# Score matmuls on 32-row slices, two heads alternating between two PSUM banks

## Chip, cores and metric

The kernel runs on one core of a Trainium2 chip. The metric is the device time of one execution, in microseconds; the median of several runs is compared.

## What is computed

A gated cross-attention block, then a gated feed-forward block, in float32 precision, for x of shape (2, 2048, 512), a context of (2, 128, 512), 16 heads of 32 channels and a hidden width of 2048:

```python
def attn(x, kv, padding_mask, ...):
    q = (layer_norm(x) @ w_q)                  # 16 heads x 32
    k, v = layer_norm(kv) @ w_kv               # 128 keys
    s = einsum('bhqd,bhkd->bhqk', q, k) * HEAD_DIM ** -0.5
    s = where(mask == 0, -1e9, s)
    return (softmax(s) @ v) @ w_proj + b_proj

x = x + tanh(g_xattn[0]) * attn(_layernorm(x), ctx, mask, ...)
x = x + tanh(g_ffn[0]) * ffn(_layernorm(x), ...)   # silu(h @ w1 + b1) @ w2 + b2, w dequantised
```

## The kernel before

The work has two halves, `attention` and `feed_forward`. The attention half handles 8 chunks of 512 tokens. Within a chunk there are four **units**, one for each group of HG = 4 heads (128 channels), 32 units in all. A value of float32 precision is carried as a rounded part and a rest (`_hi`, `_lo`, both of 4-byte type F32R), and a product is three matmuls: hi x hi, hi x lo, lo x hi.

For each unit the kernel makes queries (`queries`, 12 matmuls into `ps_qm`); a rough score matmul for each of the four token tiles (`scores_for_max`, L440, banks `ps_max0/1`), from which DVE takes each head's maximum per token (`take_max`, L746, into `maxima`); then TensorE transposes the maxima (`turn_maxima`, L451) into four rows of `ps_qm`, which ACT copies to `max_row` (L654). `scores` then computes head j, keys on partitions, 512 tokens, in one of two banks (`ps_s[j % 2]`): three matmuls for the product, and a fourth (L465) that subtracts the row of maxima with `minus_row`, a matrix of -1 in row j. The keys `k_hi[:, b, m, j, :]` have 128 rows of which all but the head's 32 are zero, so the matmul runs over 128 rows. ACT takes the exponential twice from the bank, in float32 and 16 bits (L635, L637), DVE (heads 0, 1) and POOL (heads 2, 3) form the rest `p_lo` (L769, L958). `weighted_values` (L479, L483) multiplies with values and ones, each head into its own 32 output partitions, that is with 32-column slices. DVE inverts the sums (L753) and normalises (L761). `project` multiplies a token tile of the result with the projection weights, in two halves of six matmuls. `turn_x` transposes the chunk after next.

The order on TensorE is written out in `step`: rough scores of unit k+1 around the queries of k+2, `turn_x`, the weighted values of k-1, the turned maxima of k+1, scores of heads 0 and 1 of unit k, half of the projection of tile k-5, scores of heads 2 and 3, the other half. Engines are tied by counting semaphores; `after(engine, semaphore, n)` waits for the n-th event, and an engine doesn't pass a wait. Head j of a unit waits for `p_hi_ready` of head j-2 (its bank is free then): count HG*v + j - 1. Units 0 to 4 have no projection yet. The first eight units are unrolled, the middle 16 run as a hardware loop, the last eight are unrolled again.

Of the kernel before, what the change touches and what calls it, by code (L numbers as in the profile page):

```python
# [26 lines left out]
F32 = mybir.dt.float32  # L27
# [8 lines left out]
P = 128  # L36
HEAD = 32
HG = P // HEAD
# [5 lines left out]
def after(eng, semaphore, count):  # L44

    if not isinstance(count, int) or count > 0:
        eng.wait_ge(semaphore, count)  # L47


def build(nc, x, ctx, mask, g_xattn, g_ffn, w_q, w_kv, w_proj, b_proj, g_x, b_x, g_kv, b_kv,  # L50
          ln_gamma, ln_beta, fc1_q, fc1_scales, fc1_bias, fc2_q, fc2_scales, fc2_bias, out):
    B, S, D = x.shape
    KEYS = ctx.shape[1]
# [3 lines left out]
    TT = CHUNK // P  # L57
# [5 lines left out]
    rows = "b (c t p) d -> b c t p d"  # L63
# [8 lines left out]
    with ExitStack() as whole:  # L72
        def sb(name, shape, dt, scope=whole):
            return scope.enter_context(nc.sbuf_tensor(name, shape, dt))


        ident = sb("ident", [P, P], F32)
# [19 lines left out]

        fill_col = sb("fill_col", [P, B], F32)
        ones16 = sb("ones16", [P, HEAD], BF16)
        maxima = [sb(f"maxima{n}", [P, TT, HG], F32) for n in range(2)]  # L100

# [87 lines left out]
        with ExitStack() as attn:  # L191
            def ab(name, shape, dt):
                return sb(name, shape, dt, attn)
# [4 lines left out]
            minus_row = ab("minus_row", [P, HG, KEYS], F32R)  # L198
# [3 lines left out]
            k_hi, k_lo = (ab(n, [P, B, KB, HG, KEYS], F32R) for n in ("k_hi", "k_lo"))  # L202
            bp_rows = ab("bp_rows", [P, D], F32)
            max_row = [ab(f"max_row{n}", [P, CHUNK], F32R) for n in range(2)]
# [19 lines left out]
def attention(nc, env):  # L224
# [9 lines left out]
    g = env.get  # L234
# [4 lines left out]
         "max_row", "ident", "expo", "gx_c", "bx_c", "gkv_c", "bkv_c", "x_chunks", "x_tiles", "x1_tiles", "ctx", "mask",  # L239
         "cols", "gates", "half_gate", "b2_rows"))  # L240
    B, D, KB, FB, TT, KEYS, NCHUNK, SCALE = (g(n) for n in ("B", "D", "KB", "FB", "TT", "KEYS", "NCHUNK", "SCALE"))
    maxima = g("maxima")
    (x_in, x_norm, xt_f, xt_hi, xt_lo, stats, mean_var, ln_a, ln_r1, ln_b, ln_c, ln_r2, ln_s2, ln_r, u_scale, lng_c, lnb_c,
     x1_chunks) = (g(n) for n in ("x_in", "x_norm", "xt_f", "xt_hi", "xt_lo", "stats", "mean_var", "ln_a", "ln_r1", "ln_b",
                                  "ln_c", "ln_r2", "ln_s2", "ln_r", "u_scale", "lng_c", "lnb_c", "x1_chunks"))
# [8 lines left out]
    with ExitStack() as scope:  # L254
        def sb(name, shape, dt):
            return scope.enter_context(nc.sbuf_tensor(name, shape, dt))
# [5 lines left out]
        q_hi = [sb(f"q_hi{n}", [P, CHUNK], F32R) for n in range(4)]  # L262
        q_lo = [sb(f"q_lo{n}", [P, CHUNK], F32R) for n in range(4)]
# [30 lines left out]
        o_lo = [sb(f"o_lo{n}", [P, KB, CHUNK], F32R) for n in range(2)]  # L294
        x_res = [sb(f"x_res{n}", [P, D], F32) for n in range(2)]
        x1_out = [sb(f"x1_out{n}", [P, D], F32) for n in range(2)]

        def psum(name):
            return scope.enter_context(nc.psum_tensor(name, [P, 512], F32))

        ps_max = [psum("ps_max0"), psum("ps_max1")]
        ps_s = [psum("ps_s0"), psum("ps_s1")]
        ps_o, ps_den = psum("ps_o"), psum("ps_den")
        ps_qm = psum("ps_qm")
# [27 lines left out]
        def real(i, k, n):  # L332

            return not isinstance(i, int) or 0 <= PER * i + k < n
# [84 lines left out]
        def _(pe):  # L419
            def queries(i, k, blocks):  # L420

                v, c, m = PER * i + k, (k // KB) % 2, k % KB
                if 0 in blocks:
                    after(pe, xt_hi_ready, KB * (2 * i + k // KB + 1))
                    after(pe, xt_lo_ready, KB * (2 * i + k // KB + 1))
                    after(pe, q_f_ready, v)
                    after(pe, max_row_ready, v - 1)
                block = slice(m * P, (m + 1) * P)
                last = split_product(nc, ps_qm[:, :], [(wq_hi[:, n, block], wq_lo[:, n, block]) for n in range(KB)],
                                     [(xt_hi[c][:, n, :], xt_lo[c][:, n, :]) for n in range(KB)], blocks)  # L430
                if KB - 1 in blocks:
                    last.then_inc(q_done, 1)

            def scores_for_max(i, k, tiles):

                v, b, m = PER * i + k, (k // KB) % 2, k % KB
                after(pe, q_hi_ready, v + 1)
                for t in tiles:
                    after(pe, max_taken, TT * v + t - 1)
                    nc.tensor.matmul(ps_max[t % 2][:, :], q_hi[k % 4][:, t * P:(t + 1) * P],  # L440
                                     k_hi[:, b, m, :, :].rearrange("p j n -> p (j n)"),
                                     start=True, stop=True).then_inc(max_done, 1)

            def turn_maxima(i, k):
                v = PER * i + k
                after(pe, max_taken, TT * (v + 1))

                after(pe, q_f_ready, v + 2 if real(i, k + 1, UNITS) else v + 1)
                after(pe, max_row_ready, v)
                for t in range(TT):  # L450
                    last = nc.tensor.transpose(ps_qm[0:HG, t * P:(t + 1) * P], maxima[k % 2][:, t, :], ident[:, :])  # L451
                last.then_inc(max_turned, 1)

            def scores(i, k, j):

                v, b, m = PER * i + k, (k // KB) % 2, k % KB
                if j == 0:
                    after(pe, q_lo_ready, v + 1)
                    after(pe, max_row_ready, v + 1)
                after(pe, p_hi_ready, HG * v + j - 1)  # L460
                to = ps_s[j % 2][:, :]
                nc.tensor.matmul(to, k_hi[:, b, m, j, :], q_hi[k % 4][:, :], start=True, stop=False)
                nc.tensor.matmul(to, k_hi[:, b, m, j, :], q_lo[k % 4][:, :], start=False, stop=False)
                nc.tensor.matmul(to, k_lo[:, b, m, j, :], q_hi[k % 4][:, :], start=False, stop=False)
                nc.tensor.matmul(to, minus_row[:, j, :], max_row[k % 2][:, :], start=False, stop=True).then_inc(s_done, 1)  # L465

            def weighted_values(i, k):

# [46 lines left out]
            def step(i, k):  # L515


                first, second = range(KB // 2), range(KB // 2, KB)
                if real(i, k + 1, UNITS):
                    scores_for_max(i, k + 1, (0, 1))  # L520
                if real(i, k + 2, UNITS):
                    queries(i, k + 2, first)
                if real(i, k + 1, UNITS):
                    scores_for_max(i, k + 1, (2, 3))
                if real(i, k + 2, UNITS):
                    queries(i, k + 2, second)
                if real(i, k + AHEAD, UNITS + KB):
                    turn_x(i, k + AHEAD)
                if real(i, k - 1, UNITS):
                    weighted_values(i, k - 1)  # L530
                if real(i, k + 1, UNITS):
                    turn_maxima(i, k + 1)
                if real(i, k, UNITS):
                    scores(i, k, 0)
                    scores(i, k, 1)
                if real(i, k - 5, UNITS) and not real(i, k - 5 + KB, UNITS):
                    if k % 2:
                        for blocks in (first, second):
                            project(i, k - 5, blocks)
                            project(i, k - 4, blocks)  # L540
                    return
                if real(i, k - 5, UNITS):
                    project(i, k - 5, first)
                if real(i, k, UNITS):
                    scores(i, k, 2)
                    scores(i, k, 3)
                if real(i, k - 5, UNITS):
                    project(i, k - 5, second)

# [67 lines left out]
        def _(act):  # L617
# [32 lines left out]
            def take_maxima(i, k):  # L650
                v = PER * i + k
                after(act, max_turned, v + 1)
                after(act, s_done, HG * (v - 1))
                nc.scalar.copy(max_row[k % 2][0:HG, :], ps_qm[0:HG, :]).then_inc(max_row_ready, 1)  # L654

            def outputs_hi(i, k):
                v, c, m = PER * i + k, (k // KB) % 2, k % KB
# [82 lines left out]
        def _(dve):  # L740
            def take_max(i, k, tiles):
                v = PER * i + k
                after(dve, max_turned, v - 1)
                for t in tiles:
                    after(dve, max_done, TT * v + t + 1)
                    nc.vector.reduce_max(maxima[k % 2][:, t, :], ps_max[t % 2][:, :].rearrange("p (j n) -> p j n", j=HG),  # L746
                                         AX.X).then_inc(max_taken, 1)

            def invert_sums(i, k):
# [174 lines left out]
        def _(pool):  # L924
# [97 lines left out]
                nc.gpsimd.tensor_tensor(ctx_r[:, :], var_eps[:, :], expo[:, 0, 0:B], ALU.pow).then_inc(ctx_rstd, 1)  # L1022

            def maxima_constants():
                nc.gpsimd.memset(max_row[0][:, :].bitcast(F32), 0.0)
                nc.gpsimd.memset(max_row[1][:, :].bitcast(F32), 0.0)
                link(nc.gpsimd.memset(minus_f[:, :, :], 0.0))
                link(nc.gpsimd.affine_select(out=minus_f[:, :, :], in_=minus_f[:, :, :], compare_op=ALU.not_equal,
                                             fill=-1.0, base=0, pattern=[[-1, HG], [0, KEYS]], channel_multiplier=1))
                nc.gpsimd.tensor_copy(minus_row[:, :, :], minus_f[:, :, :]).then_inc(minus_ready, 1)  # L1030

            def query_weights_lo():
# [334 lines left out]
```

## Time and profile before

| | |
|---|---|
| median of 3 runs | 1220.83 us (1220.67 to 1221.43) |
| span of the profiled execution | 1219.2 us |
| TensorE matmul busy | 1164.7 us, 96% |
| DVE busy | 675.6 us, 55% |
| ACT busy | 413.7 us, 34% |
| POOL busy | 385.3 us, 32% |
| attention half | to about 485 us |
| mean granted TensorE clock | 0.992 |

The span is that of one profiled execution, first to last instruction. PE is TensorE's matmuls, PEld its weight loads, which overlap them. A matmul's recorded duration (0.39 us for 512 columns) holds its way through the array; in a dense sequence the distance between starts is what it costs.

### The profile page before, as it was taken

The page shows a single profiled execution, that of the slowest core. Times are in us where ns is not written, and L with a number is a line of the kernel's source. Part 1 is how long each engine was busy: PE and PEld are TensorE (multiplying, and loading weights), DVE is VectorE, ACT ScalarE, POOL GpSimd, SP SyncE. Part 2 cuts the span into 40 slices and gives each one's busy share as a digit, 9 for nine tenths or more (in the row PEclk, how much of TensorE's full clock was granted, in tenths as well). Part 3 has the DMA queues.
Part 4 walks back from the last instruction along what each step waited for, and adds up shares of the span by engine and source line. Part 5 has one row for each costly group of instructions (what it writes and reads, how often), then busy time and mean ns, then how long its engine had stood idle before and what let it go on. Part 6 is the DMA issues. An engine that isn't in the chain of part 4 may idle for free.

```text
span 1219.2 us, 16062 instructions
## 1 busy us (share of the span) xinstructions
PE 1164.7 (96%) x5817; PEld 912.6 (75%) x5817; DVE 675.6 (55%) x953; ACT 413.7 (34%) x650; POOL 385.3 (32%) x381
## 2 busy tenths in 40 slices
PE   5588999999999997899999999999999999999998
PEld 3355777777776765688888888888888888888887
DVE  6778877877779576777445235235235235245222
ACT  3476666666665662333111111111112111111110
POOL 5554765766657555220112012012012012012000
PEclk9899999999999999999999999999999999999999
DMA  7110022121221135930200200100100200200000
GB/s 246 35 53 1 19 87 70 51 72 34 86 69 36 52 104 164 306 151 1 70 1 1 69 1 1 69 2 0 69 0 0 69 0 1 69 1 1 35 1 35
DMA packets 32377, 64.89 MB, mean 53 GB/s; under 512 B 2456, under 2 KB 2624, under 8 KB 31808
## 3 DMA queue, kind: packets, MB, share of 16 engines
q1 hardware_dynamic: 31560, 63.98, 15.9%
q8 instruction: 36, 0.59, 0.2%
q10 hardware_dynamic: 760, 0.14, 0.1%
q14 instruction: 21, 0.17, 0.1%
HBM read 47.34 MB, written 16.78 MB: 53 GB/s over the span
## 4 chain that ended last, share of the span: by engine, by line
PE 59%; DVE 1%; issue 0%; ACT 0%; DVEq 0%
PE ps_y L220 10%; PE ps_y L219 10%; PE ps_z L1185 10%; PE ps_z L1187 10%; PE ps_z L1186 10%; PE ps_y L218 10%; PE ps_h L1199 1%; DVE x_in L1305 0%; DVE x L1268 0%; DVE y_hi L1245 0%; DVE w_lo L176 0%; DVE w_f L170 0%; ACT w_hi L161 0%; DVE y_lo L1247 0%; DVEq L47 0%
## 5 line engine op out<-in xcount | busy, mean ns | idle before, releaser
L1245 DVE CAST y_hi<-y_f 128x512 fp32r<-128x512 f32 x128 | 63.2, 494 | 391.6 <-ACT y_f L1220 391.6
L1220 ACT ACTIVATE y_f<-ps_y,cols 128x512 f32<-128x512 f32 x128 | 87.9, 687 | 552.9 <-PE ps_y L220 552.9
L1185 PE MATMUL ps_z<-w_hi,y_hi 128*128 128x512 f32 x512 | 203.3, 397 | 3.0 <-DVE w_lo L176 3.0
L218 PE MATMUL ps_y<-xt_hi,w_hi 128*128 128x512 f32 x512 | 202.0, 395 | 2.3 <-PEq L254 2.3
L220 PE MATMUL ps_y<-xt_hi,w_lo 128*128 128x512 f32 x512 | 203.4, 397 | 0.0
L219 PE MATMUL ps_y<-xt_lo,w_hi 128*128 128x512 f32 x512 | 202.9, 396 | 0.0
L1187 PE MATMUL ps_z<-w_hi,y_lo 128*128 128x512 f32 x512 | 200.7, 392 | 0.0
L1186 PE MATMUL ps_z<-w_lo,y_hi 128*128 128x512 f32 x512 | 200.4, 391 | 0.0
L753 DVE RECIPROCAL inv_den<-ps_den 128x512 f32<-128x512 f32 x32 | 107.1, 3348 | 47.0 <-PE ps_den L483 47.0
L218 PEld LDWEIGHTS ps_y<-xt_hi,w_hi 128*128 128x128 f32 x512 | 96.2, 188 | 25.4 <-issue 2.7
L1185 PEld LDWEIGHTS ps_z<-w_hi,y_hi 128*128 128x128 f32 x512 | 96.5, 189 | 23.8 <-DVE w_lo L176 3.4
L219 PEld LDWEIGHTS ps_y<-xt_lo,w_hi 128*128 128x128 f32 x512 | 96.6, 189 | 22.7
L220 PEld LDWEIGHTS ps_y<-xt_hi,w_lo 128*128 128x128 f32 x512 | 96.2, 188 | 22.5
L1186 PEld LDWEIGHTS ps_z<-w_lo,y_hi 128*128 128x128 f32 x512 | 96.7, 189 | 20.9
L1187 PEld LDWEIGHTS ps_z<-w_hi,y_lo 128*128 128x128 f32 x512 | 96.5, 188 | 21.1
L746 DVE TENSOR_REDUCE maxima<-ps_max 128x4 f32<-128x512 f32 x128 | 82.2, 683 | 41.9 <-PE ps_max L440 41.6
L958 POOL TENSOR_TENSOR p_lo<-p_f,p_hi 128x512 f16<-128x512 f32 x64 | 78.5, 1238 | 80.7 <-ACT p_hi L637 80.7
L635 ACT ACTIVATE p_f<-ps_s,fill_col 128x512 f32<-128x512 f32 x128 | 88.3, 690 | 34.8 <-PE ps_s L465 34.1
L1247 DVE TENSOR_TENSOR y_lo<-y_f,y_hi 128x512 fp32r<-128x512 f32 x128 | 96.4, 753 | 4.4
L637 ACT ACTIVATE p_hi<-ps_s,fill_col 128x512 f16<-128x512 f32 x128 | 87.9, 687 | 0.0
L1323 POOL TENSOR_TENSOR ln_a<-x_mean_var,eps 128x4 f32<-128x4 f32 x7 | 1.5, 215 | 273.1 <-DVE x_mean_var L1290 273.1
L1341 POOL TENSOR_TENSOR x<-x,b_rows 128x512 f32<-128x512 f32 x16 | 26.3, 1670 | 153.3 <-DVE x L1305 153.3
(172 smaller groups left out, 1863.9 us busy)
## 6 DMA issues: line engine op xcount, KB each, us to landing
x_in<-in_x SPq DMA_DIRECT2D x8, 1024.0 KB, 6.4
x_res<-in_x SPq DMA_DIRECT2D x32, 256.0 KB, 2.9
x_dram<-x_out SPq DMA_DIRECT2D x32, 256.0 KB, 3.1
q_raw<-in_L_ffn_fc_q SPq DMA_DIRECT2D x8, 1024.0 KB, 14.8
s_raw<-in_L_ffn_fc_scales SPq DMA_DIRECT2D x8, 1024.0 KB, 16.1
x_in<-x_dram SPq DMA_DIRECT2D x4, 1024.0 KB, 6.0
x<-x_dram SPq DMA_DIRECT2D x4, 1024.0 KB, 5.5
out<-x_in SPq DMA_DIRECT2D x4, 1024.0 KB, 4.2
```

The source lines that it names most:

```text
L218: nc.tensor.matmul(out, s_hi, m_hi, start=(k == 0), stop=False)
L219: nc.tensor.matmul(out, s_hi, m_lo, start=False, stop=False)
L220: last = nc.tensor.matmul(out, s_lo, m_hi, start=False, stop=(k == n - 1))
L635: nc.scalar.activation(p_f[j][:, :], ps_s[j % 2][:, :], ACT.Exp, bias=fill_col[:, b:b + 1]).then_inc(p_f_ready, 1)
L637: nc.scalar.activation(p_hi[j][:, :], ps_s[j % 2][:, :], ACT.Exp, bias=fill_col[:, b:b + 1]).then_inc(p_hi_ready, 1)
L746: nc.vector.reduce_max(maxima[k % 2][:, t, :], ps_max[t % 2][:, :].rearrange("p (j n) -> p j n", j=HG), AX.X).then_inc(max_taken, 1)
L753: nc.vector.reciprocal(inv_den[:, :], ps_den[:, :]).then_inc(den_inv, 1)
L1185: nc.tensor.matmul(ps_z[t][:, :], hi, w2_hi[:, f, :], start=(f == 0), stop=False)
L1186: nc.tensor.matmul(ps_z[t][:, :], hi, w2_lo[:, f, :], start=False, stop=False)
L1187: last = nc.tensor.matmul(ps_z[t][:, :], lo, w2_hi[:, f, :], start=False, stop=(f == FB - 1))
L1220: nc.scalar.activation(y_f[f % 2][:, :], ps_y[f % 2][:, :], ACT.Silu, bias=b1_c[:, f:f + 1]).then_inc(y_f_ready, 1)
L1247: nc.vector.tensor_tensor(y_lo[f % 4][:, :], y_f[f % 2][:, :], y_hi[f % 4][:, :].bitcast(F32), ALU.subtract).then_inc(y_lo_ready, 1)
```

## The change

`maxima` becomes a 128 x 4 tiles x 4 heads x 32 array, cleared once, of which only the first of each 32 columns is written; it takes another place in memory, and a placeholder stays at the old one. Its transposes therefore have 128 columns, and head j's row of maxima lands on partition 32j, with zeros between; ACT copies all 128 rows. `minus_row` has its -1 in row 32j for head j. The score matmuls read rows 32j to 32j+32 of the keys, queries, maxima and `minus_row` alone. Two heads form a pair, and the eight matmuls of a pair alternate between the heads and so between the banks. A pair waits for `p_hi_ready` once, count HG*v + 2*pair: all exponentials of the pair before it.

```diff
-                    last = nc.tensor.transpose(ps_qm[0:HG, t * P:(t + 1) * P], maxima[k % 2][:, t, :], ident[:, :])
+                    last = nc.tensor.transpose(ps_qm[:, t * P:(t + 1) * P], maxima[k % 2][:, t, :, :].rearrange("p j d -> p (j d)"),
+                                               ident[:, :])
 
-            def scores(i, k, j):
+            def score_pair(i, k, pair):
 
                 v, b, m = PER * i + k, (k // KB) % 2, k % KB
-                if j == 0:
+                if pair == 0:
                     after(pe, q_lo_ready, v + 1)
                     after(pe, max_row_ready, v + 1)
-                after(pe, p_hi_ready, HG * v + j - 1)
-                to = ps_s[j % 2][:, :]
-                nc.tensor.matmul(to, k_hi[:, b, m, j, :], q_hi[k % 4][:, :], start=True, stop=False)
-                nc.tensor.matmul(to, k_hi[:, b, m, j, :], q_lo[k % 4][:, :], start=False, stop=False)
-                nc.tensor.matmul(to, k_lo[:, b, m, j, :], q_hi[k % 4][:, :], start=False, stop=False)
-                nc.tensor.matmul(to, minus_row[:, j, :], max_row[k % 2][:, :], start=False, stop=True).then_inc(s_done, 1)
+                after(pe, p_hi_ready, HG * v + 2 * pair)
+                heads = [(ps_s[j % 2][:, :], slice(HEAD * j, HEAD * (j + 1)), j) for j in (2 * pair, 2 * pair + 1)]
+                for to, rows, j in heads:
+                    nc.tensor.matmul(to, k_hi[rows, b, m, j, :], q_hi[k % 4][rows, :], start=True, stop=False)
+                for to, rows, j in heads:
+                    nc.tensor.matmul(to, k_hi[rows, b, m, j, :], q_lo[k % 4][rows, :], start=False, stop=False)
+                for to, rows, j in heads:
+                    nc.tensor.matmul(to, k_lo[rows, b, m, j, :], q_hi[k % 4][rows, :], start=False, stop=False)
+                for to, rows, j in heads:
+                    nc.tensor.matmul(to, minus_row[rows, j, :], max_row[k % 2][rows, :], start=False, stop=True).then_inc(s_done, 1)
 
                 if real(i, k, UNITS):
-                    scores(i, k, 0)
-                    scores(i, k, 1)
+                    score_pair(i, k, 0)
...
                 if real(i, k, UNITS):
-                    scores(i, k, 2)
-                    scores(i, k, 3)
+                    score_pair(i, k, 1)
 
-                nc.scalar.copy(max_row[k % 2][0:HG, :], ps_qm[0:HG, :]).then_inc(max_row_ready, 1)
+                nc.scalar.copy(max_row[k % 2][:, :], ps_qm[:, :]).then_inc(max_row_ready, 1)
 
-                    nc.vector.reduce_max(maxima[k % 2][:, t, :], ps_max[t % 2][:, :].rearrange("p (j n) -> p j n", j=HG),
+                    nc.vector.reduce_max(maxima[k % 2][:, t, :, 0], ps_max[t % 2][:, :].rearrange("p (j n) -> p j n", j=HG),
 
-                nc.gpsimd.memset(max_row[0][:, :].bitcast(F32), 0.0)
-                nc.gpsimd.memset(max_row[1][:, :].bitcast(F32), 0.0)
+                nc.gpsimd.memset(maxima[0][:, :, :, :], 0.0)
+                nc.gpsimd.memset(maxima[1][:, :, :, :], 0.0)
...
-                                             fill=-1.0, base=0, pattern=[[-1, HG], [0, KEYS]], channel_multiplier=1))
+                                             fill=-1.0, base=0, pattern=[[-HEAD, HG], [0, KEYS]], channel_multiplier=1))
```

## Rows read from the trace of the kernel before

**Rows 1.** The page: busy us of each engine, share of the span, instructions.
```profile
PE 1164.7 (96%) x5817; PEld 912.6 (75%) x5817; DVE 675.6 (55%) x953; ACT 413.7 (34%) x650; POOL 385.3 (32%) x381
```
**Rows 2.** Stretches: length, busy us of each engine, PEclk, DMA share, GB/s.
```profile
142.00:392.00 250.00, 250.00 (x1573) 188.99 (x1563) 194.69 (x239) 165.55 (x277) 167.18 (x156) 1.00 0.20 62
392.00:400.00 8.00, 6.04 (x37) 3.94 (x39) 5.14 (x7) 1.95 (x4) 2.45 (x3) 0.79 0.25 67
```
**Rows 3.** Timeline of PE, a steady unit: start, us, line, operands, count.
```profile
254.87 0.60 PE L494 MATMUL ps_xp<-ident,x_norm 128*128 128x128 f32 x4
255.39 0.83 PE L479 MATMUL ps_o<-p_hi,v 128*32 128x512 f16 x12
...
256.70 0.39 PE L483 MATMUL ps_den<-p_lo,ones 128*32 128x512 f16 x4
257.02 0.60 PE L451 MATMUL ps_qm<-ident,maxima 128*4 128x128 f32 x4
257.37 0.47 PE L462 MATMUL ps_s<-q_hi,k_hi 128*128 128x512 f32 x1
...
258.14 0.40 PE L465 MATMUL ps_s<-max_row,minus_row 128*128 128x512 f32 x1
...
259.30 0.39 PE L218 MATMUL ps_xp<-wp_hi,o_hi 128*128 128x512 f32 x1
...
260.66 0.39 PE L462 MATMUL ps_s<-q_hi,k_hi 128*128 128x512 f32 x1
...
263.83 0.61 PE L440 MATMUL ps_max<-k_hi,q_hi 128*128 128x512 f32 x2
```
**Rows 4.** Timeline of PEld, the first weight loads of the same unit's scores.
```profile
257.35 0.19 PEld L462 LDWEIGHTS ps_s<-q_hi,k_hi 128*128 128x128 f32 x1
257.46 0.19 PEld L463 LDWEIGHTS ps_s<-q_lo,k_hi 128*128 128x128 f32 x1
```
**Rows 5.** Timeline of ACT, the first exponential of the same unit.
```profile
258.66 0.69 ACT L635 ACTIVATE p_f<-ps_s,fill_col 128x512 f32<-128x512 f32 x1 [0.35 <-PE ps_s L465]
```
**Rows 6.** Timeline of PE, units without projection: two waits, then unit 4.
```profile
85.36 1.01 PE L440 MATMUL ps_max<-k_hi,q_hi 128*128 128x512 f32 x2 [2.07 <-DVE maxima L746]
...
101.41 1.30 PE L440 MATMUL ps_max<-k_hi,q_hi 128*128 128x512 f32 x2 [4.55 <-DVE maxima L746]
...
118.06 0.60 PE L451 MATMUL ps_qm<-ident,maxima 128*4 128x128 f32 x4
...
122.10 0.50 PE L462 MATMUL ps_s<-q_hi,k_hi 128*128 128x512 f32 x1
122.44 0.39 PE L463 MATMUL ps_s<-q_lo,k_hi 128*128 128x512 f32 x1
...
123.13 0.63 PE L440 MATMUL ps_max<-k_hi,q_hi 128*128 128x512 f32 x2
```
**Rows 7.** Timeline of ACT, first exponential of unit 4.
```profile
119.63 0.69 ACT L635 ACTIVATE p_f<-ps_s,fill_col 128x512 f32<-128x512 f32 x1 [0.35 <-PE ps_s L465]
```
**Rows 8.** Chain of work: start, us until the next link; four full-width transposes.
```profile
552.32 0.44 PE ps_h L1199 x4
```
**Rows 9.** Timelines of PE, ACT and POOL, the last two units.
```profile
449.49 0.60 PE L451 MATMUL ps_qm<-ident,maxima 128*4 128x128 f32 x4
454.25 0.69 ACT L635 ACTIVATE p_f<-ps_s,fill_col 128x512 f32<-128x512 f32 x1 [0.78 <-PE ps_s L465]
455.66 2.31 POOL L958 TENSOR_TENSOR p_lo<-p_f,p_hi 128x512 f16<-128x512 f32 x2 [5.94 <-ACT p_hi L637]
458.22 0.83 PE L479 MATMUL ps_o<-p_hi,v 128*32 128x512 f16 x12 [1.74 <-POOL p_lo L958]
464.26 0.69 ACT L635 ACTIVATE p_f<-ps_s,fill_col 128x512 f32<-128x512 f32 x1 [0.76 <-PE ps_s L465]
```

More of the change, by code:

```diff
@@ L99, in build @@
         ones16 = sb("ones16", [P, HEAD], BF16)
-        maxima = [sb(f"maxima{n}", [P, TT, HG], F32) for n in range(2)]
+        maxima_place = sb("maxima_place", [P, 2, TT, HG], F32)
         GROUP = 4
@@ L241, in attention @@
     B, D, KB, FB, TT, KEYS, NCHUNK, SCALE = (g(n) for n in ("B", "D", "KB", "FB", "TT", "KEYS", "NCHUNK", "SCALE"))
-    maxima = g("maxima")
     (x_in, x_norm, xt_f, xt_hi, xt_lo, stats, mean_var, ln_a, ln_r1, ln_b, ln_c, ln_r2, ln_s2, ln_r, u_scale, lng_c, lnb_c,
@@ L296, in attention @@
         x1_out = [sb(f"x1_out{n}", [P, D], F32) for n in range(2)]
+        maxima = [sb(f"maxima{n}", [P, TT, HG, HEAD], F32) for n in range(2)]
         def psum(name):
```

## The prediction

> **What bounds the kernel now.** I read the busy shares first [rows 1]: TensorE is busy for 96% of the span and no other engine for more than 55%. A share over the whole span says nothing of one stage, so the table of stretches comes next [rows 2]. Between 142 and 392 us TensorE is busy for 250.00 of 250.00 us at clock 1.00, while DVE, ACT and POOL have 195, 166 and 167 us of work. In this stretch a unit's time is what TensorE issues, and the one thing to watch is what becomes late once TensorE issues less. The feed-forward half behind 505 us isn't touched, and starts as much earlier or later as the attention half ends.
>
> A steady unit takes 12.70 us. Its TensorE timeline [rows 3] shows the part that is edited: turned maxima from 257.02, heads 0 and 1 from 257.37, half a projection from 259.30, heads 2 and 3 from 260.66, the other half, and the next unit at 263.83. From the turned maxima to the next unit it is **6.81 us**; this is the number that I rebuild. The 16 score matmuls cost some 0.228 us each (eight from 257.46, where the first truly streams [rows 4], to 259.30, are 0.23 each), about 3.65 us together.
>
> **Overlap in the array.** Score matmuls now read only rows 32j to 32j+32. Fewer rows don't shorten one: 512 columns stream as before. The gain is that two heads sit in different row groups. The trace has no row groups but has column groups: 28 matmuls on 32-column slices start at 255.39, and the last four of them at 256.70 [rows 3]: the 24 before take 1.31 us, 0.218 for each four, so four go in the time of one. So sharing the array works here, at 16-bit operands. What differs: each score matmul loads 128 columns of weights. The load for the first score begins at 257.35 and the next load begins, at the same moment as the first matmul truly streams, at 257.46 [rows 4]: 0.11 us per load. Two loads and two overlapping matmuls need about 0.22 us, against 0.228 for one matmul today. I take a pitch of p = 0.114 us per matmul (half of 0.228). Bounds: 0.107 below (two in the 0.213 us that 512 columns take at 2.4 GHz, near the load), 0.228 above (no overlap). I lean to the low end, because the column groups do it in this very trace.
>
> The Trainium skill, TensorE: Matmul & The Clock Gate, part 3 on packing small matmuls, says matmuls on different row groups run concurrently and gives 3.07 times for four row tiles. No run here shows it for rows. With only two groups in use it promises no more than the pitch above. The same page says a weight load's time follows its columns, not its rows; the 0.11 us row agrees, and that speaks against this change: the loads don't shrink with the slices.
>
> **A new wait.** Before, head 2 waited for head 0's second exponential and head 3 for head 1's. Now the pair (2, 3) waits for both heads 0 and 1, that is for four ACT operations. Nothing but the half projection stands between the pairs on TensorE, and everything behind (that pair, the second half of the projection, the next unit) is queued behind the wait. The early units, which have no projection, show the length of exactly this wait: exponentials start at 119.63 [rows 7] and head 3's matmul, released by the fourth, is recorded at 122.10 [rows 6], **2.47 us** later, with its weight load (it streams at 122.21, 0.11 later, since the next matmul follows at 122.44).
>
> **Changes between array shapes.** Leaving full-width work for slices isn't free. Transposes at 254.87, four times 0.11 [rows 8], end at about 255.27 and the first slice matmul comes at 255.39; the last column-group matmuls end their issue 0.218 us after 256.70, and the next operation is at 257.02 [rows 3]. That is 0.10 to 0.12 us a change. I take 0.12, with 0 and 0.17 (the part of a matmul's recorded 0.39 us that isn't streaming) as bounds. The change adds four a unit: turned maxima to pair 0 and pair 1 to projection, which count in full, and the two around the first half of the projection, which hide in the new wait. Leaving a pair also costs the last head's matmul in full (0.213 instead of p, 0.10 more) and an open weight load, 0.11. The Trainium skill, TensorEngine Tiling (Array Packing), key properties, says a change of mode drains the engine; the gaps agree. Without a drain the sum below would be 2 x 0.12 us a unit lower, about 7 us in all.
>
> **Turned maxima.** The transposes get 128 columns of weights in place of 4: 0.44 us for four [rows 8] instead of 0.35, +0.09 us a unit. ACT's copy of the row of maxima now has 128 partitions with the same 512 elements each, DVE's reduction writes the same four values per row at a stride, and POOL's two memsets clear as many elements as before: nothing, and if the strided write did cost, DVE's idle time in the steady unit covers it (195 busy of 250 us).
>
> **The steady unit rebuilt**, from the turned maxima at 0. Transposes to 0.44, change of shape to 0.56, load to 0.67: head 0 streams. Its fourth matmul starts 6p = 0.68 later, at 1.35, ends 0.39 later at 1.74, and ACT starts 0.12 later (today 258.54 to 258.66 [rows 3, 5]) at 1.86; today that is 1.64. Plus 2.47: pair 1 is released at 4.33 and streams at 4.44. TensorE got there long before: pair 0's last matmul starts at 0.67 + 7p = 1.47, the projection starts 0.21 + 0.12 + 0.11 = 0.44 later at 1.91 and takes 1.36, so it would be ready at 3.27. **It stands still for about 1 us in each unit.** Pair 1's last matmul starts at 4.44 + 0.80 = 5.24; 0.44 later, at 5.68, the second half starts, and at 7.04 the next unit. Against 6.81 this is **+0.23 us**, for 27 units (those with a projection): +6.2 us. The 1.8 us that the overlap saves per unit is thus given back: 1 us to the wait, the rest to changes of shape, loads and transposes.
>
> Early units (0 to 4) go from the turned maxima at 118.06 to the next unit at 123.13 [rows 6] in 5.07 us; by the same steps it is 5.68, +0.61. After two of them TensorE waits for DVE's maxima anyway (2.07 us at 85.36, 4.55 us at 101.41 [rows 6]), so three count: +1.8 us. The last two units run against POOL's p_lo [rows 9]. In unit 30 the exponentials of head 2 start 4.76 us after the turned maxima (449.49 to 454.25), and POOL then holds the weighted values back until 458.22. Now they start at 4.44 + 0.68 + 0.39 + 0.12 = 5.63, +0.87; in unit 31 (464.26 today), without transposes and change of shape of its own, +0.66. Together +1.5. In steady units the same delay of ACT (0.9 us, so p_lo ends some 9 us after the turned maxima instead of 8.5) is covered, since the weighted values come at 11.1.
>
> Sum: 6.2 + 1.8 + 1.5 = **+9.5 us**. The profiled execution has 1219.2 us of span and stands 1.6 us under the 1220.8 us median; I add the sum to the median and get **1230 us**.
>
> **Rivals.** (a) *Changes of shape cost nothing*, and loads are fetched ahead across them, with p = 0.107. Then pair 1 streams at 0.44 + 0.11 + 0.64 + 0.51 + 2.47 + 0.11 = 4.28, ends issue at 5.14, and the next unit is at 6.50, -0.31 us: 27 times is -8.4, early units +0.07 each, tail +1.2, so about 1214 us. The point from which it decides: where the two counted changes of shape cost nothing (0.23 - 0.24 us), the steady unit breaks even, and each load or last stream that is hidden beyond that is a gain. For it: a change at rest may be cheaper; against: 0.10 to 0.12 us at both changes in the trace. This is the case on the other side; with half of it the time is within the noise. (b) *No overlap* for 4-byte operands, or only in part. The unit then has 6 + 7 more pitches on the chain: p = 0.228 gives 13 x 0.114 = 1.5 us a unit more than the rebuilt one (less 0.10, as the last stream is hidden), 1.4 x 32 = 45 us, 1275 us; p = 0.15 gives 13 x 0.036 = 0.47, 1245 us. For it: two loads of 0.11 fill the whole slot, so any loss in ordering shows at once. (c) *The clock falls.* In 392 to 400 us TensorE was idle for 1.96 us and the granted clock of the stretch is 0.79, part of it at 1.2 GHz [rows 2]; behind the 4.55 us wait two matmuls took 1.30 us instead of 0.61 [rows 3, 6]. The new stall is 1 us, and a wait of 1.74 us in the tail left the clock alone (the twelve matmuls behind it took 0.83 us, as those at 255.39 [rows 3, 9]). Should it fall in half of the units, at 8 x (1 - 0.79) = 1.7 us each, it is 23 us, 1253 us.
>
> **How the numbers follow.** Forecast, overlap nearly full with shape changes as in the trace (1223 to 1237): 0.55. (a), 1211 to 1223: 0.22. (b) partial, 1237 to 1260: 0.09; (b) none, 1260 to 1285: 0.08. (c): 0.06. The range 1215 to 1256 leaves out no overlap, part of (a) and the ends. Faster by over 0.2% (under 1218.4; 0.2% is about what a measurement of this kernel can tell from no change) needs nearly all of (a): 0.14. Within: 0.15. Slower: 0.71.
>
> **What would show it.** The steps are right if the changed profile has score matmuls starting 0.11 to 0.12 us apart in pairs; TensorE idle before the second pair about 1 us, released by ACT's p_hi, 27 times; ACT busy without a gap over the four exponentials and then idle for over 1 us; and 0.4 us between the last score's start and the projection's. Score starts 0.2 us apart mean (b). No idle before the second pair would mean that I misread the wait, and the time would be lower. A granted clock under 1.00 between 142 and 392 us means (c).

## The result and the profile after

The changed kernel takes **1228.84 us** in the median against 1221.13 us for the kernel before, timed beside it: the ratio is 1.0059 with an interval of 1.0044 to 1.0075. It is slower by about 7.7 us; forecast were 9.5, for 1230 us.

The page of the changed kernel, busy us of each engine (it answers [rows 1]), and stretches with length, busy us of PE, PEld, DVE, ACT, POOL, then PEclk, DMA share and GB/s (they answer [rows 2]):

```profile
PE 1142.2 (93%) x5817; PEld 868.9 (71%) x5817; DVE 671.2 (55%) x953; ACT 413.9 (34%) x650; POOL 383.5 (31%) x381
...
66.00:147.00 81.00, 67.30 (x424) 44.93 (x424) 57.48 (x76) 53.41 (x90) 46.55 (x45) 0.83 0.08 27
147.00:391.00 244.00, 225.39 (x1518) 151.82 (x1516) 187.36 (x234) 158.51 (x266) 159.96 (x152) 1.00 0.21 63
```

TensorE has 22 us less to do and is no longer busy throughout the middle of the attention half: 225.39 of 244.00 us instead of all of it. The waits (engine, tile and line, for whom, us in total, times, longest) say where the rest is. First two of the kernel before, then three of the changed one:

```profile
PE ps_max L440 <- DVE maxima L746: 10.7, 6, 4.6
PE ps_s L462 <- ACT p_hi L637: 2.3, 5, 0.5
```

```profile
PE ps_s L465 <- ACT p_hi L641: 38.6, 32, 2.6
PE ps_o L485 <- POOL p_lo L962: 5.1, 3, 2.4
PE ps_max L441 <- DVE maxima L750: 3.2, 3, 1.4
```

Before, TensorE waited at its scores for ACT's p_hi 2.3 us in all, in five units; now it does in all 32, for 38.6 us. A steady unit on PE's timeline (start, us, line, operands, count, and in brackets the idle time before and who ended it), as [rows 3]:

```profile
262.30 0.66 PE L452 MATMUL ps_qm<-ident,maxima 128*128 128x128 f32 x4
262.88 0.50 PE L465 MATMUL ps_s<-q_hi,k_hi 32*128 32x512 f32 x2
263.22 0.39 PE L467 MATMUL ps_s<-q_lo,k_hi 32*128 32x512 f32 x2
...
263.68 0.40 PE L471 MATMUL ps_s<-max_row,minus_row 32*128 32x512 f32 x2
264.00 0.50 PE L218 MATMUL ps_xp<-wp_hi,o_hi 128*128 128x512 f32 x1
...
266.67 0.50 PE L465 MATMUL ps_s<-q_hi,k_hi 32*128 32x512 f32 x2 [0.99 <-ACT p_hi L641]
...
267.47 0.40 PE L471 MATMUL ps_s<-max_row,minus_row 32*128 32x512 f32 x2
267.80 0.50 PE L218 MATMUL ps_xp<-wp_hi,o_hi 128*128 128x512 f32 x1
...
269.29 0.62 PE L441 MATMUL ps_max<-k_hi,q_hi 128*128 128x512 f32 x2
```

Two heads' matmuls stand in one row ("x2") and the next two follow 0.23 us later: the pair overlaps in full, 0.115 us per matmul. From the pair's record to the projection's it is 1.12 us for eight matmuls that took 1.93 us before (257.37 to 259.30 in [rows 3]). Behind the half projection the second pair stands still for 0.99 us. From the turned maxima to the next unit it is 6.99 us against 6.81. ACT's timeline of the same unit, as [rows 5]:

```profile
264.19 0.69 ACT L639 ACTIVATE p_f<-ps_s,fill_col 128x512 f32<-128x512 f32 x1 [0.54 <-PE ps_s L471]
...
265.92 0.69 ACT L641 ACTIVATE p_hi<-ps_s,fill_col 128x512 f16<-128x512 f32 x1
267.91 0.69 ACT L639 ACTIVATE p_f<-ps_s,fill_col 128x512 f32<-128x512 f32 x1 [1.29 <-PE ps_s L471]
```

Four ACT operations (two heads, two each) run to 266.61, the pair is released at 266.67, and ACT in turn idles 1.29 us for it: the two engines work by turns.

Where the 7.4 us of span come from, by the first score record of units in both traces (difference after minus before, each rounded by itself):

| stretch | change, us |
|---|---|
| start to unit 0 | +1.2 |
| units 0 to 7 | +3.1 |
| units 8 to 24 (17 units, 12.70 to 12.88 us) | +2.9 |
| unit 25 (16.53 to 14.76 us, a wait for DVE) | -1.8 |
| units 26 to 28 | +0.3 |
| units 29 to 31 and the end of the half | +3.4 |
| feed-forward half | -1.6 |

### The profile page after: what moved, and what is told of

Same layout as the page of the kernel before. It is cut to its first block, busy times and chain, and to the rows that moved or that the text cites. A ratio compares the mean times of both kernels' runs of the same rounds, so it can differ in the third digit from the quotient of the medians.

```text
span 1226.6 us, 16058 instructions
## 1 busy us (share of the span) xinstructions
PE 1142.2 (93%) x5817; PEld 868.9 (71%) x5817; DVE 671.2 (55%) x953; ACT 413.9 (34%) x650; POOL 383.5 (31%) x381
## 4 chain that ended last, share of the span: by engine, by line
PE 58%; DVE 0%; issue 0%; ACT 0%; DVEq 0%
PE ps_y L220 10%; PE ps_y L219 10%; PE ps_y L218 10%; PE ps_z L1189 10%; PE ps_z L1191 9%; PE ps_z L1190 9%; PE ps_h L1203 1%; DVE x L1272 0%; DVE w_lo L176 0%; DVE w_f L170 0%; ACT w_hi L161 0%; DVE y_hi L1249 0%; ACT y_f L1224 0%; DVEq L47 0%; DVE y_lo L1251 0%
## 5 line engine op out<-in xcount | busy, mean ns | idle before, releaser
L962 POOL TENSOR_TENSOR p_lo<-p_f,p_hi 128x512 f16<-128x512 f32 x64 | 75.4, 1187 | 107.9 <-ACT p_hi L641 107.9
## 6 DMA issues: line engine op xcount, KB each, us to landing
s_raw<-in_L_ffn_fc_scales SPq DMA_DIRECT2D x8, 1024.0 KB, 16.2
```

## The experiments

My theory: the overlap works and is worth 1.8 us a unit; the pair's wait for four ACT operations gives 1 us of it back, the changes between array shapes, the open loads and the wider transposes the rest. Rivals: slicing itself is what costs, or the pitch doesn't come from sharing the array.

**four_banks: the wait taken away.** The pairs get four banks, so nothing of the own unit has to be waited for:

```diff
+        def score_bank(j):
+            return (ps_max if j < 2 else ps_s)[j % 2]
...
-                after(pe, p_hi_ready, HG * v + 2 * pair)
-                heads = [(ps_s[j % 2][:, :], ...
+                after(pe, p_hi_ready, HG * v)
+                heads = [(score_bank(j)[:, :], ...
... (scores_for_max, ahead of the tiles t < 2)
+                        after(pe, p_hi_ready, HG * (v - 2) + t + 1)
```

> The changed kernel, but heads 0 and 1 go to the two banks of the rough scores (free once their maxima are taken) and heads 2 and 3 to the score banks, so pair 1 no longer waits for the exponentials of pair 0. Theory (the new wait of about 1 us eats the gain): TensorE's idle time before pair 1 (0.99 us in the changed kernel) is gone, the steady unit goes from 12.88 to about 11.9 us, and the whole to 1204 us (27 x 0.95 less than 1229), perhaps 3 us more where DVE becomes late. Rival (the cost lies in the row slices and changes of shape, the wait only takes up slack that something else would claim): unit within 0.2 us of 12.88, the whole 1225 to 1229 us.

Measured: 1210.87 us, ratio 0.990 (0.988 to 0.992). PE's timeline of a steady unit, and of the unit behind one in which DVE normalises x:

```profile
240.03 1.10 PE L446 MATMUL ps_max<-k_hi,q_hi 128*128 128x512 f32 x2 [1.16 <-DVE maxima L755]
...
256.94 0.50 PE L470 MATMUL ps_max<-q_hi,k_hi 32*128 32x512 f32 x2
...
257.74 0.39 PE L476 MATMUL ps_max<-max_row,minus_row 32*128 32x512 f32 x2
258.06 0.50 PE L218 MATMUL ps_xp<-wp_hi,o_hi 128*128 128x512 f32 x1
...
259.67 0.50 PE L470 MATMUL ps_s<-q_hi,k_hi 32*128 32x512 f32 x2
```

The second pair follows the half projection without a wait, and the steady unit is 11.82 us instead of 12.88: the wait cost 1.06 us, as the theory says. The whole fell by 18 us, not 25. Units in which DVE normalises x take 13.5 us, since TensorE now waits there for DVE's maxima (1.16 us above): the expectation allowed 3 us for that, and it was more (1.7 us in each of units 5, 9, 13, 17 and 21), and unit 25 takes 17.7 us, 2.9 more than in the changed kernel.

**rows_head_by_head: slices without the pairs.** Row slices and the new layout of the maxima, but the order and the waits of before (the edit as seen from the kernel before):

```diff
-                to = ps_s[j % 2][:, :]
-                nc.tensor.matmul(to, k_hi[:, b, m, j, :], q_hi[k % 4][:, :], start=True, stop=False)
+                to, rows = ps_s[j % 2][:, :], slice(HEAD * j, HEAD * (j + 1))
+                nc.tensor.matmul(to, k_hi[rows, b, m, j, :], q_hi[k % 4][rows, :], start=True, stop=False)
... (the other three alike)
```

> Row slices and the wide turned maxima stay, but the heads go one after another as before (four matmuls of one head, then the next), with the waits of before: head j waits for head j-2. Theory (an array shared by two row groups halves the pitch, a change of shape costs 0.12 us plus an open weight load of 0.11): no overlap within a head, pitch 0.228, so 12.70 + 0.09 (transposes) + 0.12 (before head 0) + 0.23 (before head 2) + 2 x 0.22 (behind heads 1 and 3) = 13.6 us a unit, 13.4 if neighbouring heads overlap by one matmul; the whole about 1245 us (1239 to 1248). Rival (slicing costs nothing, the wait is all): unit 12.8, the whole 1224 us.

Measured: 1235.66 us, ratio 1.0115 (1.0097 to 1.0133), between the two, and for a reason that neither had. PE and PEld (weight loads) in its timeline:

```profile
255.59 0.19 PEld L464 LDWEIGHTS ps_s<-q_hi,k_hi 32*128 32x128 f32 x2 [0.17 <-POOL q_lo L931]
255.60 0.51 PE L464 MATMUL ps_s<-q_hi,k_hi 32*128 32x512 f32 x2
255.70 0.20 PEld L465 LDWEIGHTS ps_s<-q_lo,k_hi 32*128 32x128 f32 x2
255.93 0.40 PE L465 MATMUL ps_s<-q_lo,k_hi 32*128 32x512 f32 x2
...
256.73 0.50 PE L218 MATMUL ps_xp<-wp_hi,o_hi 128*128 128x512 f32 x1
...
258.31 0.49 PE L464 MATMUL ps_s<-q_hi,k_hi 32*128 32x512 f32 x1
...
259.11 0.39 PE L467 MATMUL ps_s<-max_row,minus_row 32*128 32x512 f32 x1
259.38 0.49 PE L464 MATMUL ps_s<-q_hi,k_hi 32*128 32x512 f32 x1
```

Heads 0 and 1 are written one after the other, four matmuls each, and run side by side all the same: the first matmuls of both start at 255.60, the projection at 256.73. Here the matmuls of head 1 didn't wait for those of head 0 that stand ahead of them in the program. Heads 2 and 3 go one after another: head 3 still waits for head 1's second exponential, which ends at 259.33, 0.05 us before head 3 begins. The steady unit is 12.87 us, the same as with pairs: one pair without overlap costs what the wait costs there. So the overlap doesn't need the alternating order, and the expectation, which let neighbouring heads overlap by one matmul at most (13.4 to 13.6 us a unit), was wrong. The unit is near the rival's 12.8, but slicing isn't free: what pair 0 saves goes into changes of shape and open loads.

That the whole is 7 us slower than the changed kernel comes from units in which TensorE waits for DVE's maxima: unit 2 takes 17.9 us here and 13.9 there (a wait of 3.14 us), unit 25 1.8 us more, unit 5 0.7, units 9, 13, 17 and 21 2.6 together (13.5 us here and 12.88 there; the rough scores around 250.5 start 0.44 and 0.60 us apart instead of 0.23), and unit 4 gives 1.2 back. DVE and POOL show a difference in unit 13, first of this kernel, then of the changed one:

```profile
247.07 2.19 DVE L771 TENSOR_TENSOR p_lo<-p_f,p_hi 128x512 f16<-128x512 f32 x2
247.38 2.91 POOL L960 TENSOR_TENSOR p_lo<-p_f,p_hi 128x512 f16<-128x512 f32 x2 [2.35 <-ACT p_hi L639]
```

```profile
242.16 1.22 DVE L773 TENSOR_TENSOR p_lo<-p_f,p_hi 128x512 f16<-128x512 f32 x2
243.56 2.33 POOL L962 TENSOR_TENSOR p_lo<-p_f,p_hi 128x512 f16<-128x512 f32 x2 [3.43 <-ACT p_hi L641]
```

Where DVE's and POOL's p_lo lie side by side, both are longer, by 0.97 and 0.58 us; in the changed kernel they lie apart. In the traces of all kernels (60 to 450 us) none of the 485 p_lo operations of DVE with POOL idle took over 0.70 us, and those beside POOL took 0.62 to 1.69. So they hinder each other at times; that this is what delays the maxima in these units is read from the order of the rows, and no run isolates it.

**wide_maxima_only: the turned maxima alone.** The new layout of the maxima, with `scores` as it was (on 128 rows).

> Only the layout of the maxima changes (128-column transposes, 128-row copy, strided reduction output, minus_row at 32j); the score matmuls run on 128 rows, head by head, with the waits of before. Theory: transposes take 0.09 us more a unit and nothing else does: unit 12.79, the whole 1224 us. Rival (the strided write on DVE or the 128-row copy on ACT costs too): the reductions over 0.69 us or the copy over 0.6 us, and the whole over 1226 us.

Measured: 1221.48 us, ratio 1.0004 (0.9995 to 1.0014). The steady unit is 12.76 us, +0.06 instead of the +0.09 expected: over 27 units that is 1.6 us, of which the whole shows nothing that can be measured (its unit 25, with the wait for DVE, is 1.3 us shorter than before). The strided reduction takes 1.29 us for two tiles in both kernels, the copy 0.59 us on 128 partitions and 0.58 on 4: neither costs anything that counts.

**pairs_full_rows: the order and waits alone.** In `score_pair` every `[rows, ...]` becomes `[:, ...]`.

> The changed kernel with the alternating order and the waits per pair, but the score matmuls read all 128 rows again, so two heads can't share the array and there is no change of shape. Theory: pitch 0.228 and the same wait; from the turned maxima 0.44 + 0.11 + 6 x 0.228 + 0.51 + 2.47 + 0.11 = 5.0, + 8 x 0.228 + 1.36 = 8.2 us against 6.81 before and 6.99 changed, unit 14.1; the whole about 1268 us (1262 to 1273). Rival (the pitch of 0.115 doesn't come from sharing the array): unit under 13.3, the whole under 1245 us.

Measured: 1262.46 us, ratio 1.033 (1.030 to 1.036). Its timeline:

```profile
261.92 0.71 PE L465 MATMUL ps_s<-q_hi,k_hi 128*128 128x512 f32 x2
262.46 0.63 PE L467 MATMUL ps_s<-q_lo,k_hi 128*128 128x512 f32 x2
...
263.85 0.39 PE L218 MATMUL ps_xp<-wp_hi,o_hi 128*128 128x512 f32 x1
...
266.38 0.73 PE L465 MATMUL ps_s<-q_hi,k_hi 128*128 128x512 f32 x2 [1.01 <-ACT p_hi L641]
```

Two matmuls take 0.46 us here, 0.23 us on slices. The unit is 14.06 us (14.1 expected). The same order and waits without sharing the array cost 34 us more than the change.

**four_banks_together: all four heads at once.** As four_banks, with pair 1 directly behind pair 0:

```diff
                     score_pair(i, k, 0)
+                    score_pair(i, k, 1)
...
-                if real(i, k, UNITS):
-                    score_pair(i, k, 1)
```

> As four_banks, and pair 1 follows pair 0 directly, with the whole projection behind both, so that TensorE changes its shape twice a unit less. Theory (leaving a pair costs about 0.33 us and entering 0.12 + 0.11): the steady unit drops from 11.82 to about 11.3 us, units in which DVE normalises x stay at 13.4 or more, as DVE sets them; the whole 1198 to 1203 us against four_banks' 1211. Rival (changes of shape are cheap, or ACT's eight exponentials become the limit): unit at 11.7 or more, the whole within 3 us of 1211.

Measured: 1211.97 us, ratio 0.988 (0.984 to 0.992). Right in the steady unit and beyond, wrong in the whole:

```profile
209.82 0.50 PE L470 MATMUL ps_max<-q_hi,k_hi 32*128 32x512 f32 x2
209.85 0.50 PE L470 MATMUL ps_s<-q_hi,k_hi 32*128 32x512 f32 x2
...
210.64 0.41 PE L476 MATMUL ps_s<-max_row,minus_row 32*128 32x512 f32 x2
210.99 0.50 PE L218 MATMUL ps_xp<-wp_hi,o_hi 128*128 128x512 f32 x1
...
241.51 1.39 PE L446 MATMUL ps_max<-k_hi,q_hi 128*128 128x512 f32 x2 [3.73 <-DVE maxima L754]
```

```profile
229.53 5.72 DVE L809 TENSOR_SCALAR x_norm<-x_in,x_mean_var,ln_r 128x512 f32<-128x512 f32 x4 [0.73 <-PE ps_xp L505]
```

All four heads overlap: 16 matmuls in 1.17 us from the first record to the projection's. The steady unit is 10.86 us (11.3 expected; I had counted on two changes of shape less, not on four heads at once). But a unit with the normalisation takes 16.2 to 17.4 us: DVE's four tiles take 5.72 us, TensorE waits 3.73 us for its maxima, and the granted clock goes down with it. Why four tiles take 5.72 us here and 3.85 in the changed kernel can be read there, from DVE's four tiles, its last two alone, and POOL's operation beside them:

```profile
235.12 3.85 DVE L805 TENSOR_SCALAR x_norm<-x_in,x_mean_var,ln_r 128x512 f32<-128x512 f32 x4 [0.89 <-PE ps_xp L500]
236.04 2.94 DVE L805 TENSOR_SCALAR x_norm<-x_in,x_mean_var,ln_r 128x512 f32<-128x512 f32 x2
235.74 1.52 POOL L933 TENSOR_TENSOR q_lo<-q_f,q_hi 128x512 fp32r<-128x512 f32 x1 [1.48 <-ACT q_f L628]
```

Two tiles take 0.92 us before POOL is at work or as it begins, the two beside POOL 2.94. In four_banks_together POOL is busy from before the first tile (o_lo from 229.41), and all four take about 1.5 us. The stretch of one such unit of four_banks_together:

```profile
181.60:199.00 17.40, 13.67 (x85) 8.97 (x84) 12.53 (x13) 8.38 (x14) 9.14 (x8) 0.80 0.12 32
```

**before_four_banks: the control.** The kernel before with the four banks.

> The kernel before (128-row score matmuls, head by head) with heads 0 and 1 in the banks of the rough scores, so no head waits for an exponential of its own unit. Theory: steady units of before have no such wait on TensorE, so 12.70 stays; only units 0 to 4 gain, some 0.4 to 1 us each, and DVE may take that back: 1218 to 1221 us. Rival (four banks alone make the gain of four_banks): 1212 us or less.

Measured: 1221.22 us, ratio 0.998 (0.997 to 0.999) and steady units of 12.71 us as before. The kernel before took 1224.79 us beside it: banks alone bring 2 to 3 us at most.

**Relieving DVE.** Two tiles of `x_norm` per chunk go to ACT, behind its exponentials; POOL computes -mean * r:

```diff
+                for t in range(2, TT):
+                    nc.scalar.activation(x_norm[:, t, :], x_in[:, t, :], ACT.Identity, bias=ln_nb[:, t:t + 1],
+                                         scale=ln_r[:, t:t + 1]).then_inc(norm_ready, 1)
```

> four_banks_together, with two of the four x_norm tiles of a chunk computed by ACT behind its exponentials (x * r - mean * r; two small POOL operations more per chunk) instead of by DVE. Theory (with the score wait gone, DVE is what ends the unit that normalises x: 5.7 us for four tiles where POOL works beside it, TensorE idle 3.73 us and then half a clock): DVE has 2.9 us less there, the unit drops from 17.3 to about 13 us, the clock stays up, the whole 1185 to 1193 us. Rival (ACT becomes late, or POOL's p_lo): unit still over 15 us, the whole 1205 us or more.

> four_banks with the same move of two x_norm tiles to ACT. Theory: the unit that normalises drops from 13.55 to 11.9 us, eight of them, and the whole from 1211 to about 1199 us. Rival: DVE wasn't the limit there, under 3 us of change.

> four_banks_together with all four x_norm tiles on ACT. Theory: DVE has no such work left, the unit drops to 11 to 12 us; ACT has 2.7 us more in it and delays the copy of the outputs, the transposes of x in the next unit may wait; 1178 to 1190 us. Rival (ACT late): TensorE idle before the x transposes instead, no better than with two tiles.

Measured: together_act2 **1176.35 us**, ratio 0.9625 (0.961 to 0.964); four_banks_act2 1194.22 us, 0.977 (0.975 to 0.980); together_act4 1183.77 us, 0.969 (0.967 to 0.971). The first two gained more than expected; the third lies in its 1178 to 1190 us. In the first the units with the normalisation fell to 10.8 us (unit 13, 16.28 before the move; the four units of a chunk average 11.0) and TensorE is back at its work, as the stretch of together_act2 shows:

```profile
174.00:338.00 164.00, 161.32 (x1199) 111.09 (x1196) 139.20 (x172) 128.85 (x218) 122.76 (x118) 1.00 0.24 74
```

Four tiles on ACT are worse than two: such units take 11.7 us. four_banks_act2 has 11.75 us in every steady unit, 0.7 more than together_act2's average.

**before_four_banks_act2: the second control.**

> Control for together_act2 (1176 us): the same four banks and the same move of two x_norm tiles to ACT, but the score matmuls of before, on 128 rows and head by head. Theory (its gain comes from four heads sharing the array, DVE's relief only lets it through): TensorE sets the unit at 12.70 us as before, only the wait in unit 25 and some of the early waits go, 1212 to 1217 us. Rival (DVE's relief is the gain): 1200 us or less.

Measured: 1213.48 us, ratio 0.994 (0.992 to 0.996), units of 12.67 us. Of the 45 us that together_act2 gains, the banks and DVE's relief make 8 without the slices; 37 us need the heads to share the array.

## Why the prediction was right

*The overlap* (p = 0.114): 0.115 measured, and pairs_full_rows gives the other side. The sign that I named, starts 0.11 to 0.12 us apart, isn't what the trace has: the two heads start together (262.881 and 262.885) and the next two 0.23 us later, so only the mean is 0.115. My doubt, that two weight loads of 0.11 us fill the slot, was wrong: the loads of different row groups run side by side too (255.59 and 255.70 above, two in each).

*The wait.* Rebuilt at 4.33 us after the turned maxima, measured 4.37 (262.30 to 266.67); TensorE idle 1.06 rebuilt, 0.99 measured; four_banks removes it and gets 1.06 us back.

*Changes of shape.* From the turned maxima to the pair's record 0.56 us rebuilt and 0.58 measured, with the change and 0.44 for the transposes. From the last score's start to the projection's record 0.33 us rebuilt (0.44 less the load) and 0.32 measured. What I had too long is the pair itself: I let head 1 start one pitch behind head 0, and both start together, so the last matmul starts 0.8 us behind the first record where I had 0.91. The unit came to 6.99 instead of 7.04 us. Rival (a), changes of shape for nothing, falls with these rows. A steady unit grew by 0.18 us (12.70 to 12.88), with 0.23 forecast.

*The sum* hit because terms were off in both directions, and that is luck. Steady units: +6.2 forecast; units 6 to 24 gave 0.16 us each, 26 to 28 0.09, and unit 5 got shorter by 0.8 since its wait for DVE vanished: some +2.5 in all. No step had the 1.2 us before unit 0 (0.8 of it a longer wait for the DMA of wkv, 2.8 us against 2.0), nor the 1.8 us that unit 25 gave back, nor the 1.6 us of the feed-forward half: there some matmuls at half clock stood behind TensorE's wait for DVE's w_lo before (2.98 us) and stand ahead of it now, and the wait is shorter (1.42 us).

The early units were to cost 1.8 and cost 3.7 (units 0 to 4), which is again a difference of two misses. Units 0, 3 and 4, taken at 0.61 us each, grew by 2.6, 2.0 and 3.1. Units 1 and 2, taken at nothing because TensorE waits for DVE's maxima there [rows 6], got shorter by 0.6 and 3.4: behind the new stall these two waits are gone (10.7 us of such waits in all before, 3.2 now). In all five rival (c) was at work. There is no projection to fill the time, so the stall is longer, and the clock falls behind it:

```profile
70.50 0.80 PE L465 MATMUL ps_s<-q_hi,k_hi 32*128 32x512 f32 x2 [2.59 <-ACT p_hi L641]
71.09 0.63 PE L467 MATMUL ps_s<-q_lo,k_hi 32*128 32x512 f32 x2
71.52 0.63 PE L469 MATMUL ps_s<-q_hi,k_lo 32*128 32x512 f32 x2
```

Two matmuls take 0.43 us instead of 0.23. Of the like stretches of the kernel before and of the changed one the first is

```profile
66.00:143.00 77.00, 67.64 (x419) 45.93 (x419) 60.81 (x73) 52.35 (x88) 47.76 (x45) 0.98 0.08 28
```

and the second stands above, with a mean granted clock of 0.83 in place of 0.98. As an estimate from these two numbers, with a clock that is either 1.00 or 0.50, some 27 us of the 81 ran at the lower level, and 3 of the 77. In the steady stretch, with 0.99 us of idle time per unit, it stays at 1.00. My rebuilding of these units had the same 2.5 us of stall in it, but I priced rival (c) with the steady stall only. The tail was to cost 1.5 us and cost 3.4: the delay of ACT makes TensorE wait for POOL's p_lo, 2.43 us against 1.74 [rows 9], as forecast, and the matmuls behind it run at the lower clock:

```profile
464.82 1.47 PE L485 MATMUL ps_o<-p_hi,v 128*32 128x512 f16 x12 [2.43 <-POOL p_lo L962]
```

Twelve take 1.47 us, 0.83 in [rows 9]. So the mechanism, the unit and the sign were right: the pair's wait gives back what the overlap saves. The terms of the sum were each off by 2 to 4 us (steady units too high by 3.7, early units and tail too low by 1.9 each, three changes without a term) and cancelled to within 2 us.

*The rival on the other side* was nearer than its place in the text: not by cheaper changes of shape, but by one wait less. The step that I didn't take was to ask whether four banks were free at that moment.

## What to carry to other kernels

Heads with 32 channels can share the array at 4-byte operands too, four at a time: here 16 score matmuls went from 3.65 to 1.17 us a unit. But price what the pieces wait for as a group before the matmuls. Here a pair needed all four ACT operations of the pair before it, and the two engines took turns where they had worked side by side. Give such a group its own banks, then look at once for the engine that is late next (here DVE, in one unit of four), and move its work before judging the change.

## What the runs showed of the hardware

- Matmuls on different row groups overlapped without regard to program order where no wait stood between them: heads written one after another (rows_head_by_head) started 0.01 us apart, and three matmuls of head 0 that stand ahead of head 1's first in the program came after it.
- Four 32-row matmuls with 128-column loads at 4 bytes take 0.23 us together (four_banks_together), as one on 128 rows does; the weight loads of different row groups overlap as well (four begin within 0.03 us at 209.82).
- A change between row slices and full width costs about 0.1 us plus the open load of 0.11 us (0.58 us from the turned maxima to the pair, of which 0.44 are transposes; 0.32 us from the last score to the projection's record, of which 0.21 are its 512 columns), like that between column slices and full width [rows 3].
- The granted clock was 0.50 in stretches behind TensorE waits of 2.5 us in the early units, and 1.00 throughout with 0.99 us waits in each unit.
- DVE's p_lo took 1.22 us for two alone and 2.19 us beside POOL's. DVE's x_norm took 0.54 to 0.55 us a tile in the 44 tiles with POOL idle (all traces, 60 to 450 us) and 1.45 us on average in the 130 with POOL at work throughout. The rows go together without exception on the idle side, but no run takes POOL's work away alone.
